# An RWKV layer and a gated layer on eight cores: the channel-mix stage begun inside the projection stage, other groups squared by ScalarE, and weight loads in other places

**Profile.** The page is one execution under the profiler, slowest core; times in us unless marked ns, Lnnn a source line. Parts: engine busy times, 40 slices in busy tenths (PEclk is TensorE's granted clock), DMA queues, the critical chain, the costliest instruction groups (busy, mean ns, idle before and its releaser), DMA issues.

```text
span 2757.0 us, 46055 instructions; the slowest of 8 cores (2733.0 to 2757.0 us)
## 1 busy us (share of the span) xinstructions
PE 2555.5 (93%) x16896; PEld 1677.3 (61%) x16896; DVE 1292.4 (47%) x1816; ACT 864.2 (31%) x1236; POOL 240.4 (9%) x568
## 2 busy tenths in 40 slices
PE   4699995499999999998999999999999999999998
PEld 2244442276767777775444444777777777777775
DVE  4587884478787878341434444222222222222222
ACT  6356651366666666552000000111111111111110
POOL 2112120101111111100000000000000000000000
PEclk9899998799999999999999999999999999999999
DMA  9956557855555555756898987801111111111100
GB/s 197 225 200 214 190 187 188 183 191 182 178 202 178 199 188 188 185 124 152 259 259 245 258 249 230 194 26 57 43 39 39 39 39 39 47 39 49 55 35 31
DMA packets 275055, 401.51 MB, mean 146 GB/s; under 512 B 49552, under 2 KB 151952, under 8 KB 274832
## 3 DMA queue, kind: packets, MB, share of 16 engines
q1 hardware_dynamic: 208848, 253.85, 29.3%
q0 software_dynamic: 25088, 46.14, 11.2%
q10 hardware_dynamic: 40896, 98.58, 9.6%
HBM read 276.87 MB, written 159.38 MB: 158 GB/s over the span
## 4 chain that ended last, share of the span: by engine, by line
PE 79%; DMA 9%; DVE 4%; ACT 4%; issue 3%; ACTq 0%; SPq 0%; DVEq 0%; POOL 0%; POOLq 0%
PE psum L1259 24%; PE psum L820 13%; PE psum L1131 12%; PE psum L1273 12%; PE psum L457 8%; PE psum L837 4%; DMA arena<-fk_d 4%; PE psum L859 2%; DMA arena<-w_d 2%; DMA w_d<-arena 1%; DMA arena<-x 1%; PE psum L443 1%; PE psum L1120 1%; PE psum L877 1%; DMA arena<-y_d 1%
## 5 line engine op out<-in xcount | busy, mean ns | idle before, releaser
L1259 PE MATMUL psum<-arena 128*128 128x256 bf16 x6144 | 674.6, 273 | 4.1 <-DVE arena L1162 4.1
L1259 PEld LDWEIGHTS psum<-arena 128*128 128x128 bf16 x6144 | 601.8, 98 | 77.8 <-issue 4.5
L820 PE MATMUL psum<-arena 128*128 128x256 bf16 x4096 | 482.2, 280 | 43.7 <-ACT arena L994 42.4
L820 PEld LDWEIGHTS psum<-arena 128*128 128x128 bf16 x4096 | 409.8, 100 | 106.5 <-issue 47.3
L1131 PE MATMUL psum<-arena 128*128 128x512 bf16 x1920 | 420.5, 382 | 18.0 <-DMA arena<-fk_d 18.0
L457 PE MATMUL psum<-arena 128*128 128x512 bf16 x1536 | 354.0, 388 | 40.1 <-ACT arena L596 27.0
L1285 ACT ACTIVATE arena<-psum 128x512 bf16<-128x512 f32 x192 | 114.6, 597 | 841.5 <-PE psum L1259 841.5
L1291 DVE SCALAR_TENSOR_TENSOR arena<-psum,arena 128x512 bf16<-128x512 f32 x192 | 132.9, 692 | 505.9 <-PE psum L1259 501.8
L1131 PEld LDWEIGHTS psum<-arena 128*128 128x128 bf16 x1920 | 188.6, 98 | 249.9 <-issue 27.8
L1273 PE MATMUL psum<-arena 128*128 128x512 bf16 x1536 | 334.0, 379 | 0.0
L457 PEld LDWEIGHTS psum<-arena 128*128 128x128 bf16 x1536 | 152.6, 100 | 218.8 <-issue 58.3
(11 more groups left out here) (93 smaller groups left out, 1882.9 us busy)
## 6 DMA issues: line engine op xcount, KB each, us to landing
w_d<-arena SPq DMA_DIRECT2D x96, 512.0 KB, 4.1
arena<-w_d SPq DMA_DIRECT2D x64, 768.0 KB, 6.1
arena<-x SPq DMA_DIRECT2D x68, 512.0 KB, 8.8
fk_d<-arena ACTq DMA_DIRECT2D x128, 256.0 KB, 5.0
arena<-fk_d SPq DMA_DIRECT2D x32, 1024.0 KB, 9.8
x_tm<-arena ACTq DMA_DIRECT2D x32, 512.0 KB, 2.6
arena<-x_tm SPq DMA_DIRECT2D x32, 512.0 KB, 10.7
y_tm<-arena ACTq DMA_DIRECT2D x32, 512.0 KB, 6.8
```

What stands on the lines that cost most here:

```text
L820: ins = e.matmul(fkb[2 * (g % 2) + j // 2][:, :, j % 2, :], fwk_sb[g][:, kc, j * 128:j * 128 + 128], mk2[i % 2][:, kc, :], start=(kc == 0) ...
L1259: ins = e.matmul(bank[2 * (n % 2) + w][:, 256 * j:256 * j + 256], (wg_sb, wu_sb)[w][:, kc, hc * 128:hc * 128 + 128], yf[i % 2][:, kc, :], ...
```

**Old kernel.**

- time, median of 3 runs (lowest to highest): 2757.8 us (2750.51 to 2932.57)
- profiled execution's own time: 2758.56 us
- its span on the slowest core (all cores): 2757.0 us (2733.0 to 2757.0)
- granted TensorE clock, lowest to highest of the eight cores: 0.968 to 0.970
- PE, DVE, ACT busy: 2555.5, 1292.4, 864.2 us (93%, 47%, 31%)
- PE's share of the chain of waits that ended last: 79% (DMA 9%, DVE 4%, ACT 4%)

**Task.**

```python
xn = layer_norm(x, ln1_w, ln1_b); lx = time_shift(xn)
k = (xn * time_mix_k + lx * (1 - time_mix_k)) @ w_key        # v, r alike
out = wkv(exp(time_decay), time_first, k, v)                 # a scan over T
x1 = x + out * sigmoid(r) @ w_output
xn2 = layer_norm(x1, ln2_w, ln2_b); lx2 = time_shift(xn2)
fk = (xn2 * f_time_mix_k + lx2 * (1 - f_time_mix_k)) @ f_w_key        # 1024 x 4096
fr = (xn2 * f_time_mix_r + lx2 * (1 - f_time_mix_r)) @ f_w_recept
att = x1 + sigmoid(fr) * (square(relu(fk)) @ f_w_value)
y1 = _layernorm(x + att)
h = silu(y1 @ w_gate.T / 127) * (y1 @ w_up.T / 127)                   # 3072 wide
return _layernorm(y1 + h @ w_down.T / 127)
```

**Change tried.**

1. Step 0 of A: two of the four tiles get their layer norm on VectorE (`bn_stats`), and VectorE mixes all of k before v.
2. The 12 MB of `wo`, `fwk` 0 and 1 and `fwr` leave the start of the program. `wo` is asked for in step 2 of A, `fwk` 0 to 3 in steps 3 to 6, `fwk` 4 to 7 inside step 7, where halves of the k and v weights have had their last use, and `fwr` after step 7.
3. Steps 0 to 6 of A: ScalarE applies the next step's layer norm ahead of this step's exponentials, and one unit's load is asked for earlier.
4. Step 7 of A: the output product, sums, apply, transposes, evacuations and mixes of step 0 of C stand among its products instead of behind them.
5. Stage C: ScalarE squares groups 1, 3, 7 (before: 0, 2, 7), VectorE the others; ScalarE's relu of group 0 stands in front of the second tile's sums.

Core of the diff:

```diff
-    fwk_sb = [bf16v(Y0 + 2048 * j, DC, 512) for j in range(8)]
-    w_sb = {p: bf16v(Y0 + 4096 + 4096 * j, DC, 1024) for j, p in enumerate("kvr")}
-    fwr_sb = bf16v(Y0 + 16384, DC, 1024)
+    fwk_sb = [bf16v(Y0 + c, DC, 512) for c in (0, 2048, 16384, 18432, 4096, 8192, 6144, 10240)]
+    w_sb = {p: [bf16v(Y0 + 4096 + 4096 * j + 2048 * h, DC, 512) for h in range(2)]
+            for j, p in enumerate("kvr")}
+    fwr_sb = bf16v(Y0 + 12288, DC, 1024)
     dn = f32v(Y0 + 20480, DC, 512)
     mk2 = [bf16v(Y0 + 20480 + 1024 * j, DC, 256) for j in range(2)]
     mr2 = [bf16v(Y0 + 22528 + 1024 * j, DC, 256) for j in range(2)]
...
             u = a_unit(i)
+            if i == NA - 1:
+                e.wait_ge(W_o[0], 16 * 4)
+                e.wait_ge(W_o[1], 16 * 4)
+                e.wait_ge(A_tp, 8 * NA)
+                c_y_load(e, 0)
             for p in range(4):
                 e.wait_ge(A_d2, 8 * i + 2 * p + 2)
...
                 if p == 1 and i >= 1:
                     w_store(e, u)
+                if p == 2 and 1 <= i < NA - 1:
+                    w_load(e, a_unit(i + 1))
+                if i == NA - 1:
+                    if p == 0:
+                        e.wait_ge(A_mr, 64)
+                        c_x_load(e, 0)
+                        c_x_load(e, 1)
+                    elif p == 1:
+                        w_load(e, u + 2)
+                    elif p == 2:
+                        c_y_load(e, 1)
             if i == NA - 1:
-                c_first_loads(e)
-                w_load(e, u + 2)
+                e.wait_ge(A_mm, 24 * i + 14)
+                c_x_load(e, 2)
             for p in range(4):
                 e.wait_ge(A_er, 4 * i + p + 1)
                 a_store(e, i, p, 2, ers[p]).then_inc(A_oe[p], 16)
-                if p == 0 and i == NA - 1:
+                if p == 1 and i == NA - 1:
                     w_store(e, u + 1)
                     w_load(e, u + 3)
                 if i < NA - 1:
-                    if p == 1:
-                        w_load(e, a_unit(i + 1))
+                    if p == 1 and i == 0:
+                        w_load(e, a_unit(1))
                     elif p == 2:
                         if i >= 1:
                             w_store(e, u + 1)
                         w_load(e, a_unit(i + 1) + 1)
         w_store(e, 14)
...
     def a_gpsimd(e):
-        for p in range(2):
-            a_factors(e, p)
+        a_factors(e, 0)
+        for s in range(2):
+            e.wait_ge(A_v0, 2 * s + 2)
+            ln_rstd(e, s, A_p0, 2 * s)
+        a_factors(e, 1)
         a_factors(e, 2)
-        a_factors(e, 3)
-        e.dma_start(wo_sb, wo_h.rearrange("(c p) o -> p c o", p=128)).then_inc(w_o, 16)
-        for j in range(2):
-            fwk_load(e, j)
-        e.dma_start(fwr_sb, fwr_h.rearrange("(c p) o -> p c o", p=128)).then_inc(w_fr, 16)
...
             if i < NA - 1:
                 e.wait_ge(A_mr, 8 * i + 8)
                 e.tensor_copy(xn[:, :, 0:1], xn[:, :, 512:513]).then_inc(A_cy, 1)
+            if i == NA - 1:
+                a_last_gpsimd(e, u)
+                continue
             if i >= 1:
                 w_carry(e, u + 1)
             a_carry_ln(e, i)
+            if i == 2:
+                e.dma_start(wo_sb, wo_h.rearrange("(c p) o -> p c o", p=128)).then_inc(w_o, 16)
+            elif 3 <= i < 7:
+                fwk_load(e, i - 3)
             if i < NA - 1:
                 w_init(e, a_unit(i + 1))
                 w_init(e, a_unit(i + 1) + 1)
             if i < NA - 2:
+                a_factors(e, 2 * (i + 2) - 1)
                 a_factors(e, 2 * (i + 2))
-                a_factors(e, 2 * (i + 2) + 1)
-        e.wait_ge(A_mm, 24 * (NA - 1) + 16)
-        for j in range(2, 6):
-            fwk_load(e, j)
-        u = a_unit(NA - 1) + 2
-        w_init(e, u)
...
+    def a_last_gpsimd(e, u):
+        n = 24 * (NA - 1)
         e.wait_ge(A_mr, 64)
         e.memset(xn2[:, :, 0:1], 0.0).then_inc(C_cy, 1)
+        e.wait_ge(A_mm, n + 6)
+        fwk_load(e, 4)
+        e.wait_ge(A_mm, n + 8)
+        fwk_load(e, 5)
+        w_init(e, u + 2)
+        w_carry(e, u + 1)
+        c_factors(e, 0)
+        a_carry_ln(e, NA - 1)
+        e.wait_ge(A_mm, n + 14)
+        fwk_load(e, 6)
+        e.wait_ge(A_mm, n + 16)
+        fwk_load(e, 7)
+        w_carry(e, u + 2)
+        w_init(e, u + 3)
+        w_carry(e, u + 3)
+        e.wait_ge(A_mm, n + 24)
+        e.dma_start(fwr_sb, fwr_h.rearrange("(c p) o -> p c o", p=128)).then_inc(w_fr, 16)
...
                 a_product(e, i, w, oc, 24 * i + m)
                 if i < NA - 1 and m >= 8:
                     a_transpose(e, i + 1, m - 8)
+                if i == NA - 1 and m in (3, 7):
+                    c_out(e, 0, (m // 4,))
             if i == NA - 1:
-                c_out(e, 0)
+                c_transpose(e, 0, (0, 1))
             if i == 0:
-                e.wait_ge(w_r, 16)
+                e.wait_ge(w_r, 32)
             e.wait_ge(A_mr, 8 * i + 8)
             for oc in range(DC):
                 a_product(e, i, "r", oc, 24 * i + 16 + oc)
+                if i == NA - 1 and oc in (1, 3):
+                    c_transpose(e, 0, (2 + oc // 2,))
...
+        for s in range(2):
+            e.wait_ge(A_x[2 + s], 16)
+            e.bn_stats(bst[s][:, 0:6], xt4[2 + s][:, 0:512])
+            e.bn_stats(bst[s][:, 6:12], xt4[2 + s][:, 512:1024]).then_inc(A_v0, 1)
+            e.wait_ge(A_v0, 2 * s + 1)
+            e.bn_aggr(agg[s], bst[s]).then_inc(A_v0, 1)
+        for s in range(2):
+            e.wait_ge(A_p0, 2 * s + 2)
+            e.tensor_scalar(xt4[2 + s], xt4[2 + s], agg[s][:, 0:1], rstd[s], ALU.subtract,
+                            ALU.mult).then_inc(A_a0, 1)
         for dc in range(DC):
             if dc % 2 == 0:
                 a_delta(e, 0, dc // 2)
             a_mix(e, 0, dc, "k", A_mk)
+        for dc in range(DC):
             a_mix(e, 0, dc, "v", A_mv)
         for i in range(NA):
-            u, more, w = a_unit(i), i < NA - 1, i >= 1
+            u, w = a_unit(i), i >= 1
+            if i == NA - 1:
+                a_last_vector(e, u)
+                continue
             a_shift(e, i, 0)
...
+        i = NA - 1
+        for dc in range(4):
+            a_mix(e, i, dc, "r", A_mr)
+        a_shift(e, i, 0)
+        for dc in range(4, 8):
+            a_mix(e, i, dc, "r", A_mr)
+        a_times_v(e, i, 0)
+        a_shift(e, i, 1)
+        w_y(e, u)
+        c_x1(e, 0, (0, 1))
+        a_times_v(e, i, 1)
+        w_scan(e, u + 1)
+        c_x1(e, 0, (2, 3))
+        a_shift(e, i, 2)
+        w_ratio(e, u + 1)
+        a_times_v(e, i, 2)
+        w_scan(e, u + 2)
+        a_shift(e, i, 3)
+        w_y(e, u + 1)
+        a_times_v(e, i, 3)
+        w_ratio(e, u + 2)
+        for dc in range(4):
+            c_mix(e, 0, dc)
+        w_y(e, u + 2)
+        for dc in range(4, 8):
+            c_mix(e, 0, dc)
+        w_scan(e, u + 3)
+        w_ratio(e, u + 3)
...
-        for q in range(4):
+        for q in range(2):
             a_sums(e, 0, q)
-        for q in range(4):
+        for q in range(2):
             a_apply(e, 0, q)
...
-            more = i < NA - 1
+            if i == NA - 1:
+                a_last_scalar(e, u)
+                continue
+            a_apply(e, i + 1, 0)
+            a_apply(e, i + 1, 1)
             a_exp_k(e, i, 0)
             a_exp_k(e, i, 1)
-            if more:
-                a_apply(e, i + 1, 0)
-                a_apply(e, i + 1, 1)
+            a_apply(e, i + 1, 2)
+            a_apply(e, i + 1, 3)
...
             a_exp_k(e, i, 2)
             a_exp_k(e, i, 3)
...
+    def a_last_scalar(e, u):
         i = NA - 1
-        a_carry_factor(e, i)
-        a_exp_r(e, i, 0)
+        a_exp_k(e, i, 0)
+        a_exp_k(e, i, 1)
+        w_recip(e, u)
+        a_exp_k(e, i, 2)
+        a_exp_k(e, i, 3)
+        c_sums(e, 0, 0)
+        a_exp_k(e, i, 4)
+        a_exp_k(e, i, 5)
+        c_sums(e, 0, 1)
         w_recip(e, u + 1)
-        c_sums(e, 0, 0)
-        a_exp_r(e, i, 1)
-        c_sums(e, 0, 1)
-        a_exp_r(e, i, 2)
+        a_exp_k(e, i, 6)
+        a_exp_k(e, i, 7)
         c_apply(e, 0, 0)
         c_apply(e, 0, 1)
+        a_carry_factor(e, i)
+        for dc in range(4):
+            c_evac(e, 0, dc)
+        a_exp_r(e, i, 0)
+        c_evac(e, 0, 4)
+        c_evac(e, 0, 5)
+        w_recip(e, u + 2)
+        a_exp_r(e, i, 1)
+        c_evac(e, 0, 6)
+        c_evac(e, 0, 7)
+        a_exp_r(e, i, 2)
         a_exp_r(e, i, 3)
-        w_recip(e, u + 2)
         w_recip(e, u + 3)
...
-    ACT_SQ = (0, 2, 7)
+    ACT_SQ = (1, 3, 7)
...
+        return bank[(6 if i == 0 else 4) + t % 2]
...
                 c_x1(e, i + 1, (2, 3))
             if w:
                 w_scan(e, v + 1)
+            c_relu2(e, i, 0)
+            if w:
                 w_ratio(e, v + 1)
                 w_y(e, v)
-            c_relu2(e, i, 1)
+            c_relu2(e, i, 2)
             if w:
                 w_scan(e, v + 2)
```

(99 more changed lines are left out.)

27 lines of the change are left out of this document (2 added, 25 removed).

**Outcome.** Change in run time: -2.5%.

The changed kernel takes 2684.7 us (median of 4 runs, 2680.6 to 2686.79). Its ratio to the kernel before is 0.9746, with a 95% interval of 0.9716 to 0.9776: 2.2 to 2.8% faster, about 70 us. The ratio is taken from undisturbed runs; the median of all four runs of before, 2823.38 us, holds disturbed ones, so the profiled executions are compared here. The profiled execution took 2686.79 us; its slowest core is core 0 with a span of 2685.3 us, as it was core 0 with 2757.0 us before.

A forecast was written before the change was run, and what follows sets the result against it. TensorE was taken to bound the kernel, busy for 2555.5 of 2757.0 us. The terms 22 + 8 + 42 + 14 = 86 us gave 2672 us, expected within 2640 to 2715.

The forecast's parts named there:

- start of A: Start of A: of 56.5 us waits, split layer norm saves some 5, DMA relief cuts 22.5 and 10.7; total 22 us.
- later steps of A: Inside A's later steps: applying the layer norm earlier gives perhaps 8 us.
- passage from A to C: Step 7 of A into C: early y load and overlapped work win 42 of 63 us of waits; DMA remains.
- stage C: Stage C: group 2's waits for group 0's square mostly go, group 4 may wait about 1 us; 14 of 26 us.
- The strongest way to the other side: 12 steps lose 48 us to VectorE's squares behind scans; 42 and 14 us never come; 2776 us; over 2% slower: 0.02.

**Why the prediction was near in its time and wrong in its passage.**

The forecast was 2672 us within 2640 to 2715, and faster; 2684.7 us and a ratio of 0.9746 came. The sum had four terms, 86 us in all; they measured 71.5 us, as differences of stretches between landmarks on TensorE's timeline, on the slowest core:

| term | forecast, us | measured, us |
|---|---|---|
| start of A | 22 | 2.3 + 24.0 = 26.3 |
| later steps of A | 8 | 12.2 |
| passage from A to C | 42 | 31.7 - 16.1 = 15.6 |
| stage C | 14 | 17.4 |

That the time lies only 12.7 us from the forecast is partly luck: the other three terms gave 11.9 us more than forecast, against 26.4 us that the passage lacks.

**The main cause of the gain** is that TensorE waits less: in step 1 of A for exponentials that stood behind a crowded DMA (24.0 us), in step 7 for the y tile of the scan's results and the work around it (31.7 us), in the later steps of A (12.2 us), and in stage C, mostly through the lowered clock behind its waits (17.4 us). Step 0 of stage C gave 16.1 us back.

**The passage failed.** The step that failed counted 42 of the 63 us of waits as won and left the late weights and slow unit loads a rest of 21. The overlap did what it was to do: the wait for the y tile fell from 37.3 to 2.2 us, and step 7 became 31.7 us shorter (no run put the overlap alone back, so this rests on the two profiles). But 48.7 us of waits stayed, not 21, since the longest came back at another place: one wait of 32.3 us for the square of key group 0 on VectorE, where 14.0 had been. That square stands behind two unit scans and the residual sums of x tile 3, and these behind their own loads and those of the units ahead of them: 12.9 and 21.4 us for a unit instead of the usual 6.0, 23.0 for x tile 3 instead of 8.4.

The loads were no faster before the change. From the last transposes of step 6 to the square of group 0 the DMA engines moved this, first before (147 us, DMA share 0.79), then after (131 us, 0.90):

```profile
DMA packets 18025, 27.50 MB, mean 187 GB/s; under 512 B 736, under 2 KB 9568, under 8 KB 18016
DMA packets 17503, 27.52 MB, mean 210 GB/s; under 512 B 704, under 2 KB 8512, under 8 KB 17495
```

The same bytes, 14 MB of late weights among them on both sides (7 MB as they land), had 16 us less to land in. Before, a unit's load took 14.7 us there in the median and a y tile's 19.6, and TensorE stood behind the y tile; with that wait gone the loads hold up the square.

With the receptance weights cut to an eighth and the 2 MB of value weights put off, step 0 of stage C fell from 75.8 to 63.2 us (medians of the cores) and the kernel to 2662.05 us. With the weights of key groups 4 to 7 and the receptance weights cut to an eighth, step 7 became another 12.5 us shorter. These two runs show the late weights as the cause. Putting the key stage's own work in front of the scan units, with all weights loaded, only moved the wait and left step 0 of C at 75.6 us. The failure of reasoning was to count DMA once, as a share of 0.7 to 0.8 over the old passage, and not again over the shorter passage that the change itself was to make.

The Trainium skill, in "DMA: Bandwidth & Descriptors", section "Queues, rings and completion order", says that each DMA engine takes turns between the queues that have work for it, a packet at a time. The runs fit that: the weights go through GpSimd's queue and the unit loads through SyncE's, and with 5.5 MB of weights left out or put off unit 16's load took 5.24 us, where its scan had begun 15.6 us after the load was asked for, with a wait of 16.3 us for it.

**The start was right in size, and its reasons only in part.** The prediction laid the 22.5 us wait to an exponential behind the second chunk's x load, and the 10.7 us wait to a mix behind unit 0's stores and load. The timeline of the kernel before has the two waits at these places:

```profile
40.74 17.96 PE L457 MATMUL psum<-arena 128*128 128x512 bf16 x72 [10.67 <-DVE arena L474]
...
125.27 8.00 PE L457 MATMUL psum<-arena 128*128 128x512 bf16 x24 [22.50 <-ACT arena L596]
```

The first ends at 40.7 us, in step 0, before any unit is stored or loaded: VectorE had mixed without a pause since 25.1 us. The second ends at 125.3 us, in step 1, and the chain that ended last has unit 0's way in front of it:

```profile
80.42 20.01 DMA w_d<-arena
100.49 17.69 DMA arena<-w_d
...
124.44 0.70 ACT arena L596
```

The sum of a wait without its place in time let the prediction's readings stand. With 12 MB of weights asked for at the start again, 21.3 us of the second wait returned and step 1 took 72.2 instead of 48.2 us, so the relief of the DMA was its cause, as forecast, and it took nearly the whole wait. The first stayed at 6.2 us in that run, so its 4.6 us came from mixing all of k first, or from what else changed in step 0, and not from the DMA. The layer norm on two engines gave 3.0 us of the forecast 5.

**The later steps of A** gained 12.2 us on the slowest core. With the apply put back behind the exponentials they took 238.1 us (median of the cores), and 230.2 to 232.6 in four runs that keep it early, which fits the forecast 8 us. But the changed kernel's own profile has 238.1 us as well, at a granted clock of 0.94 to 0.98 and with 2.9 us of waits on its slowest core, so the 8 us hold only against those four; the rest was not split. And the weights moved into these steps cost there: with them at the start the five steps took 224.7 us on all cores.

**Stage C was right in size by another mechanism.** The forecast counted 14 us of shorter waits. The waits fell only from 26.0 to 21.0 us, since group 4 now waits up to 1.5 us in each step, as was feared. But each of the 11 waits of 2.3 to 2.7 us had lowered the clock behind it (64 matmuls took 8.7 to 8.8 us), and the ten of 1.5 us in the steps after the first two did not (32 matmuls took 3.65): the key matmuls took 465.5 instead of 482.2 us. With the old squares and order alone put back they took 480.9 us, and steps 1 to 13 of the stage 610.4 instead of 592.8.

The strongest way to the other side, squares that cost each step 4 us and a passage that wins nothing, came only in part: the square did stand behind the loads, in one step.

**What to carry to other kernels.**

When work is overlapped to close a gap, count the bytes again over the shorter stretch: the same 27.5 MB that had 147 us to land now crowd the loads that the next chain hangs on. Look first at the late big loads, and at which of them are not needed yet (here a weight tile of a later stage; moving that one alone was not tried). Look up where in time a wait lies before naming its cause. A short wait that returns every step costs its own length and the lowered clock behind it: here waits of 0.2 to 1.2 and of 1.5 us in a step, with full clock behind them, were cheaper than one of 2.3 with 1.66 us of slower matmuls behind it.

**What the runs showed of the hardware that was not expected.**

A pause of 2.68 us in front of 64 matmuls cost another 1.66 us: 8.81 instead of 7.15 us, at a granted clock of 0.57 over the next 4.0 us. Shorter pauses behave either way: one of 1.57 us in the kernel after was followed by 32 matmuls in 5.32 us, ten of 1.50 or 1.51 us by 32 in 3.65 us each; but with step 0 of the key stage in another order, one of 1.50 us was followed by 32 in 4.95 us. The Trainium skill, in "TensorE: Matmul & The Clock Gate", section "Part 1: The HAM clock gate (the "warmup" mystery)", says that an idle TensorE falls to 1.2 GHz and that activity releases it to 2.4; these rows agree.

The clock also fell while TensorE was busy without a break. Two stretches of the kernel after in step 2 of A, core 0:

```profile
130.00:146.00 16.00, 16.00 (x63) 6.70 (x62) 14.23 (x20) 14.17 (x22) 10.39 (x17) 0.82 0.76 272
146.00:154.00 8.00, 8.00 (x39) 3.63 (x37) 5.45 (x8) 4.46 (x6) 0.53 (x1) 1.00 0.34 132
```

For 16 us the granted clock was 0.82, between the two levels, and then 1.00 again with TensorE as busy. Four of five steps of that core took 47.6 us where 44.9 is what they take at full clock (224.7 us for five steps). The Trainium skill, in the same section, names a state at 13/16 of full clock from a limit on the current of a die; 0.82 fits it, but here it went away under the same work. With the early weights put back at the start it showed on no core in these steps (granted clock 1.00 from 150 to 370 us, against 0.94 from 125 to 365 with the change). But in four other runs with the early weights where the change puts them, most cores had 0.98 to 1.00 in these steps and only a few 0.94 or 0.95, so the place of the weights is not shown as the cause.
